# A fifth table looked up by products in the last quad of a recommendation tower, with its strips of sums placed anew

**Profile.** One profiled execution on the slowest core, in us unless ns is written; L12 is line 12 of the kernel. 1 busy time (PEld: TensorE's weight loads), 2 busy tenths in 40 slices (PEclk: granted clock), 3 DMA queues, 4 the chain that ended last, 5 costly groups with the idle time before them and its releaser, 6 DMA issues.

```text
span 198.4 us, 3398 instructions
## 1 busy us (share of the span) xinstructions
PE 175.7 (89%) x1223; PEld 138.7 (70%) x1223; DVE 131.0 (66%) x225; ACT 92.3 (47%) x309; POOL 134.0 (68%) x140
## 2 busy tenths in 40 slices
PE   0949799999999769699899689999999999999973
PEld 0723244453545339599899678999987998998862
DVE  2274557955699959969879868683387356356624
ACT  3554354544885355558748734643424314211330
POOL 3777777777778877877777877787788777750000
PEclk9999999999999999999999999999999999999999
DMA  5967999999968616987928811111111111110000
GB/s 162 322 214 231 359 325 374 387 353 335 281 177 316 201 25 191 361 342 248 406 80 281 304 21 26 30 22 26 30 26 20 30 20 26 30 26 0 0 3 2
DMA packets 12230, 32.81 MB, mean 165 GB/s; under 512 B 3310, under 2 KB 4694, under 8 KB 11062
## 3 DMA queue, kind: packets, MB, share of 16 engines
q1 hardware_dynamic: 7846, 28.20, 41.5%
q0 software_dynamic: 4224, 4.33, 9.7%
q10 hardware_dynamic: 144, 0.07, 0.1%
HBM read 32.51 MB, written 0.08 MB: 164 GB/s over the span
## 4 chain that ended last, share of the span: by engine, by line
POOL 61%; issue 19%; PE 15%; DMA 3%; DVE 2%; ACT 0%
POOL rows L502 61%; PE h_ps L1156 6%; PE h_ps L1117 4%; DMA ids_sb<-in_ids 1%; PE sel_ps L1156 1%; DMA rows<-in_tbl,ids_sb 1%; PE zt_ps L1156 1%; PE zt_ps L1093 1%; DVE z L657 0%; PE looked_ps L1173 0%; PE zt_ps L1107 0%; DVE h_lo L686 0%; ACT h_hi L961 0%; DVE s L628 0%; DVE kept L695 0%
## 5 line engine op out<-in xcount | busy, mean ns | idle before, releaser
L502 POOL DMA_INDIRECT rows<-in_tbl,ids_sb x132 | 133.2, 1009 | 42.3 <-issue 39.9
L1117 PE MATMUL h_ps<-zt_hi,w_hi 128*128 128x256 f32 x168 | 47.3, 282 | 1.3 <-DVE zt_lo L665 1.3
L1117 PE MATMUL h_ps<-zt_lo,w_hi 128*128 128x256 f32 x168 | 46.9, 279 | 0.0
L1117 PE MATMUL h_ps<-zt_hi,w_lo 128*128 128x256 f32 x168 | 46.8, 279 | 0.0
L1117 PEld LDWEIGHTS h_ps<-zt_hi,w_hi 128*128 128x128 f32 x168 | 31.6, 188 | 2.8 <-issue 2.4
L1117 PEld LDWEIGHTS h_ps<-zt_lo,w_hi 128*128 128x128 f32 x168 | 31.5, 188 | 0.4
L1117 PEld LDWEIGHTS h_ps<-zt_hi,w_lo 128*128 128x128 f32 x168 | 31.5, 188 | 0.0
L622 DVE SCALAR_TENSOR_TENSOR kept<-low_spread,const_sb,h_ps 96x512 f32<-96x512 uint8 (+1 forms) x24 | 17.6, 741 | 7.3 <-PE h_ps L1018 7.2
L593 DVE TENSOR_REDUCE strip_sums<-piece 128x26 f32<-128x1664 f32 x12 | 22.0, 1876 | 0.0
L835 ACT ACTIVATE onehot<-a_ps 128x512 fp32r<-128x512 f32 x25 | 14.9, 595 | 15.0 <-PE a_ps L1009 14.4
L879 ACT ACTIVATE piece<-piece 128x64 f32<-128x64 f32 x80 | 19.2, 247 | 0.2 <-DMA piece<-in_stream 0.2
(11 more groups left out here) (133 smaller groups left out, 316.4 us busy)
## 6 DMA issues: line engine op xcount, KB each, us to landing
piece<-in_stream SPq DMA_DIRECT2D x12, 832.0 KB, 7.1
piece<-in_small SPq DMA_DIRECT2D x9, 1024.0 KB, 15.1
piece<-in_stream SPq DMA_DIRECT2D x4, 640.0 KB, 7.3
rows<-in_tbl,ids_sb POOLq DMA_INDIRECT x132, 2.8
piece<-in_w SPq DMA_DIRECT2D x2, 768.0 KB, 19.2
low_spread<-low_dram SPq DMA_DIRECT2D x6, 192.0 KB, 8.8
low_spread<-low_dram SPq DMA_DIRECT2D x3, 256.0 KB, 17.4
piece<-in_w SPq DMA_DIRECT2D x1, 512.0 KB, 14.8
```

Source lines behind the costliest of these rows:

```text
L502: nc.gpsimd.indirect_dma_start(out=rows[:, slot, t, f * D:(f + 1) * D], out_offset=None, in_=tables[f], in_offset=bass.IndirectOffsetOnAxi ...
L1117: last = nc.tensor.matmul(out_ap, lhs[a][:, k, m * P:(m + 1) * P], rhs[b][:, k * NB:(k + 1) * NB], start=(k == 0 and (a, b) == terms[0]), ...
```

**Timings so far.**

| what | value |
|---|---|
| median of 3 runs | 200.44 us (200.38 to 202.27) |
| profiled execution, own time | 200.2 us |
| its span | 198.4 us |
| TensorE (PE) busy | 175.7 us, 89% |
| PE busy from 120 to 180 us | 10.00 + 9.99 + 9.92 + 10.00 + 9.66 + 10.00 of 60 us |
| VectorE (DVE) busy | 131.0 us, 66% |
| ScalarE (ACT) busy | 92.3 us, 47% |
| GpSimd (POOL): 132 gathers | 133.2 us, 1009 ns each, and 39.9 us of issue between them |
| granted TensorE clock | 1.000 of full |

**Computes.**

```python
e = jnp.stack([tbl_0[ids[:, 0]], ..., tbl_38[ids[:, 38]]], axis=1)   # (2048, 39, 64)
s = jnp.sum(e, axis=-1)
z = s[:, _ROW] * s[:, _COL]                                          # 741 pairs
h = jnp.concatenate([z, dense_ctx], axis=1)
h = jnp.maximum(h @ W_top1 + b_top1, 0.0)                            # 757 -> 512
h = jnp.maximum(h @ W_top2 + b_top2, 0.0)                            # 512 -> 256
y = h @ W_top3                                                       # 256 -> 1
```

**Patch.** Quad 3 looks up five streamed tables instead of four, so steps 6 and 7 gather five tables instead of six. The fifth table's strips are summed at the end of step 3 (VectorE) and in step 3 (ScalarE), and split in step 4. A fifth lookup goes into step 4: the five are done after pieces 2, 3, 4, 6 and 7 of the first layer. On ScalarE, the fifth one-hot comes before `h1_high` of the second half. Strip 3 of the first table is summed at the end of step 0 instead of before step 0's pairs.

```diff
-STREAMED = (0, 0, 3, 4)
+STREAMED = (0, 0, 3, 5)
...
-VECTOR_STRIPS = {0: ([(0, 0), (0, 2)], [(0, 3)], [(1, 0), (1, 2)]),
+VECTOR_STRIPS = {0: ([(0, 0), (0, 2)], [], [(0, 3), (1, 0), (1, 2)]),
                  1: ([(1, 3)], [], [(2, 0), (2, 2)]),
                  2: ([(2, 3)], [], [(3, 0), (3, 2)]),
-                 3: ([(3, 3)], [], [])}
+                 3: ([(3, 3)], [], [(4, 0), (4, 2), (4, 3)])}
 SCALAR_STRIPS = {0: [(0, 0, 20), (1, 0, 4)], 1: [(1, 4, 20), (2, 0, 8)], 2: [(2, 8, 20), (3, 0, 12)],
-                 3: [(3, 12, 20)]}
-
-SPLITS = {1: ([0], [], [1]), 2: ([], [2], []), 3: ([], [], [3])}
+                 3: [(3, 12, 20), (4, 0, 20)]}
+
+LOOK_AT = ((2, 4, 6, 7), (2, 3, 4, 6, 7))
+
+SPLITS = {1: ([0], [], [1]), 2: ([], [2], []), 3: ([], [], [3]), 4: ([], [4], [])}
...
                 pairs(g + 1, nxt, 1)
+                kept_of(3, 4)
                 h1_low(g, 1)
-                kept_of(3, 4)
+                kept_of(4, 5)
...
                 strips_of(2, 4)
+                hots(4, 5)
                 h1_high(g, 1)
-                hots(4, 5)
...
                 for n in range(1, 2 * M1):
                     first_layer(n // 2, n % 2)
-                    if n in (2, 4, 6):
-                        look(n // 2 - 1)
-                    if n == 2 * M1 - 1:
-                        look(3)
+                    if n in LOOK_AT[found > QT]:
+                        look(LOOK_AT[found > QT].index(n))
```

**Effect.** Run time went up by 2.0%.

| what | before | changed |
|---|---|---|
| time, median | 200.7 us (200.38 to 204.12, 5 runs) | 204.65 us (203.8 to 209.51, 5 runs) |
| ratio to before | | 1.020, 95% interval 1.014 to 1.025 |
| profiled execution, own time and span | 200.2 and 198.4 us | 209.51 and 207.3 us |
| PE / DVE / ACT / POOL busy | 175.7 / 131.0 / 92.3 / 134.0 us | 180.9 / 137.3 / 97.2 / 128.4 us |

The kernel became slower, by 2%. The profiled execution of the changed kernel is itself 5 us above its median, and it came to step 0 at 79.6 us, 6.0 us later than the one of before; so the two traces are compared by the length of each step and not by their spans. A second trace of the changed kernel (experiment 1) gives the same lengths behind step 2, within 0.1 us.

What follows compares the result with a forecast made beforehand. Row gathers set the pace to about 113 us, then TensorE, with DVE feeding both. Work 1.1, waits 1.0 and 0.8, less 0.3 us for gathers, gave +2.6 us: 203.0 us, range 200.6 to 204.2.

Steps and rivals of the forecast that it cites:

- The saved gathers: Four of 132 gathers dropped, 5.0 us of issue behind the 113 us mark: already slack, worth 0.3 us at most.
- Step 4, work and waits of the fifth lookup: TensorE in step 4: 1.1 us more work, waits of 1.0 us for the first kept product, 0.8 us for the second.
- Step 3, counted as zero: No loss inside step 3; three DVE strips, 5.46 us at its end, only delay the first kept product to near 143.2.
- The strip moved behind step 0's pairs, counted as zero: Can remove step 0's 1.8 us wait for pairs, but DVE has the same strips before step 1's row sums: 0.
- The gathers as a floor at 113 us: Row gathers pace the kernel up to about 113 us; in step 2 TensorE loses 1.8 us before the third lookup.

Runs made afterwards that it cites:

- experiment 1: The changed kernel run again with no edit, for a second trace: 205.46 us median, ratio 1.023 (1.015 to 1.030) to the kernel before.

**Why the prediction was right in its direction and too small.**

**The main cause.** The kernel went from 200.7 to 204.65 us, past the forecast of 203.0 us and past the 204.2 us at the top of its range. TensorE, which is busy nearly without a gap from step 3 on, got more to do and more to wait for, while the gathers that were saved had long left the path. Behind step 2 the changed kernel needs 81.5 us in place of 78.1: 1.2 us more in step 3 (idle time of TensorE), 2.1 in step 4 (1.1 of work, 1.0 of waits), 0.5 in step 5 (0.8 of work, less a wait of 0.3 that went), and 0.3 less in the rest.

**The saved gathers are worth next to nothing: right.** The prediction took four gathers (5.0 us of issue) as slack already, worth 0.3 us at most. The last one is now issued at 169.6 us for a sum at 189.4. Nor are the 0.3 us by which the stretch behind step 5 became shorter theirs: kernels that laid their front out for five tables and still gathered six had them too (29.9 us; 30.3 with a layout for four). Where these 0.3 us come from wasn't settled. The wait of 0.3 us that went from step 5 stood behind a row sum that waited 0.4 us for gathers; it is gone as well in kernels that gather six tables and start later, so it needn't be theirs either.

**Step 4, work and waits of the fifth lookup: right in sum, wrong in both parts.** Forecast were 1.1 us of work, 1.8 us of waits for kept products and 0.3 us back, so 2.6 us; steps 4 and 5 together grew by 2.5 to 2.6 us. That the sums agree is luck. The waits were 1.0 to 1.1 us and the work 1.9 us: 1.1 in step 4 and 0.8 in step 5, where ten collecting products took 1.90 us and eight had taken 1.06, and the forecast had 0.3 for the fifth collection. Of the waits the forecast gave 1.0 us to VectorE being late with the first kept product behind three strips, and 0.8 us to pairs that hold up the second. VectorE was late as forecast (its first kept product came 6.9 to 7.1 us behind the last `zt_lo` of step 3, 6.0 before), and 0.3 to 0.5 us of wait stand there, 0.6 to 0.7 at the second. But the strips aren't needed for the loss: with the lookup and without the three strips TensorE still waited 1.3 us, all of it at the second, and step 4 took 18.8 us against 19.1 with both; with the strips and the lookups two pieces of the first layer apart it waited for no kept product, and step 4 took 17.2 us. The wait comes from two lookups standing one piece of the first layer apart, while VectorE puts `h_lo` and pairs between two kept products, 3.3 us from start to start.

**Step 3, counted as zero: this step failed.** The prediction followed VectorE's strips and left out ScalarE's 20 more row sums and the transfer behind them. Step 3 became 1.2 us longer. The row sums' own time isn't the cause: with the fifth table's ScalarE strip only asked for ahead of its other strips, all the row sums stayed and step 3 fell from 16.9 to 15.65 us, its length of before (15.7). In the changed kernel that transfer stands in SyncE's program behind one whose buffer comes free only when a strip at the end of step 2 has been summed; ScalarE waits 1.4 to 1.6 us for it, the second `h_hi` comes late, and TensorE waits. These 1.2 us added to the forecast give 204.2 us.

**The strip moved behind step 0's pairs, counted as zero: it held in the changed kernel's two traces, and not elsewhere.** Step 0 won the 1.8 us forecast, nearly (13.6 to 12.0). Step 1 gave it back, as forecast, and more: with this move alone step 1 took 17.6 us in place of 14.4, in the changed kernel 16.2 and 16.8. Two waits stand there: TensorE's for pairs that stand behind four strips in place of three (2.4 us, 0.6 before), and ScalarE's for a strip (3.2 us with the move alone, 0.2 before). By the order of SyncE's program that strip, too, is queued behind a buffer now freed later; no run altered this order alone. Steps 0 to 2 together took 46.1 and 46.6 us in the changed kernel's traces, which came to step 0 at 79.6 and 77.1 us, and 46.7 in the kernel before. With the move alone they took 47.5 us, and in two variants of the changed kernel that came to step 0 at 74 to 75 us 47.6 and 47.7; without the move and with no gather wait left they took 45.9. So the move cost from 0.2 us to 1.8 us against that last trace, and what sets the amount stays open.

**The gathers as a floor at 113 us: too strong.** They were said to pace the kernel up to there. They held 0.8 us: where step 0 began over 77 us, step 2 became 0.7 to 0.9 us shorter, and most of the late start stayed to the end. The wait of TensorE for the third lookup in step 2, 1.8 us, which the prediction put down to them, fell only to 0.9 us in both traces of the changed kernel, where no row sum waits for gathers any more.

**Later starts and the front.** The traces of the changed kernel began step 0 at 77.1 and 79.6 us, the one of before at 73.6. The start isn't what makes the median longer, as far as launches with an equal mean granted clock can tell: of those at 0.983 of full, from several sessions, ten of the kernel before took 200.2 to 201.6 us (middle 200.8) and four of the changed one 203.8 to 205.2 us (middle 204.6). The 3.8 us between them are close to the 3.5 us lost behind step 2. The front laid out for five tables, alone, took 200.4 to 201.2 us in three such launches, and over all its runs gave a ratio of 1.002 (0.997 to 1.007), so it is no main cause. How the few tenths that are left divide between the start and steps 0 to 2 stays open.

**What to carry to other kernels.**

Before transfers are placed on one in-order queue, ask for each what the transfer ahead of it waits for: a load whose own buffer is long free is as late as the buffer of its neighbour, and an engine off the critical path then passes that on to the one that is on it. When gathers are traded for work on other engines, find first which engine has no idle time left in the stages where both act; here the saved 5.0 us lay on an engine that was already ahead. A small step (a strip moved past a wait) should be followed into the next stage, on every engine whose data depends on it, before it is counted as a gain.

**What the runs showed of the hardware.**

TensorE's clock fell after a pause in the front. In the first trace of the changed kernel TensorE waited 2.3 us for a piece of a small table near 23 us, and the windows (columns: length, PE, PEld, DVE, ACT, POOL busy, granted clock, DMA share, GB/s) read:

```profile
20.00:25.00 5.00, 1.61 (x5) 0.68 (x5) 3.39 (x8) 1.01 (x2) 3.78 (x5) 0.97 1.00 306
25.00:30.00 5.00, 4.86 (x19) 2.02 (x23) 1.13 (x4) 1.19 (x2) 3.78 (x5) 0.50 1.02 318
30.00:35.00 5.00, 5.00 (x26) 1.98 (x19) 2.49 (x4) 1.92 (x4) 3.78 (x5) 0.85 1.04 329
```

In the trace of before it was busy 3.75 us of the first stretch and kept the full clock:

```profile
20.00:25.00 5.00, 3.75 (x25) 1.41 (x25) 2.93 (x7) 1.68 (x3) 3.78 (x5) 1.00 1.01 352
```

The granted clock of 0.50 is the lower of the two levels, 1.2 GHz. The Trainium skill, "TensorE: Matmul & The Clock Gate", section "What's actually happening", says that the engine runs at 1.2 GHz after idling and at 2.4 GHz when busy; the trace agrees, with 0.50 behind the pause and 1.00 later. Step 0 began 6.0 us later in that trace than in the one of before.

A low clock in the front doesn't by itself bring a late start. In the kernel with the fifth lookup and without the fifth table's strips step 0 began at 73.95 us, against 73.61 before, and its windows hold this one:

```profile
15.00:20.00 5.00, 5.00 (x17) 1.99 (x16) 1.40 (x2) 1.80 (x3) 3.78 (x5) 0.50 0.85 277
```

What goes with a late start in all eight traces is TensorE's wait for a piece of a small table between 20 and 25 us: 0 and 0.5 us where step 0 began before 74 us, 1.5 us where it began at 74.9, and 2.1 to 3.1 us where it began at 77.1 or later. The kernel with the strip move alone, laid out for four tables as before, had such a wait and start too (3.1 us, 77.9 us), so the fifth table isn't needed for it. Whether it comes more often with five tables stays open: of 19 launches of the kernel before on one chip 5 had a mean granted clock of 1.000 (199.7 to 200.4 us; the others 200.2 to 204.3 us), and of the changed kernel's 9 none had.
